# Non-local block in fp32 on one core: tiles grouped by four, another order of the second image's projections

## The chip, the core and the metric

The kernel runs on one core of a Trainium2 chip. The metric is device time in microseconds (us), the median of several executions. The core has a matrix engine (TensorE, "PE" in the profile), VectorE ("DVE"), ScalarE ("ACT"), GpSimd ("POOL") and SyncE ("SP"), which here only starts DMA transfers. TensorE writes into PSUM; the other engines read it from there.

## The reference

`x` has the shape [2, 256, 80, 80] in fp32; an image has n = 6400 positions and 256 channels, and the inner width is 128.

```python
g_x = _proj(x, g_w, g_b).reshape(b, CI, n).transpose(0, 2, 1)
theta_x = _proj(x, theta_w, theta_b).reshape(b, CI, n).transpose(0, 2, 1)
phi_x = _proj(x, phi_w, phi_b).reshape(b, CI, n)
f = jnp.einsum('bnc,bcm->bnm', theta_x, phi_x)
f_div_C = jax.nn.softmax(f, axis=1)
y = jnp.einsum('bnm,bmc->bnc', f_div_C, g_x)
y = y.transpose(0, 2, 1).reshape(b, CI, h, w)
W_y = _proj(y, W_w, W_b)
return W_y + x
```

The softmax runs over n for each m. So the 6400 scores of a given m can be a row of one partition, and the sum over n that divides them can be put into g instead.

## The kernel before, in words

**Tiles.** 128 values of m are a tile T: 50 tiles for each image, 100 in all, numbered 0 to 99 (`LAST`). For its tile the kernel computes the scores (128 rows of 6400), the row maximum, the exponentials and their sum, the reciprocal of the sum (`inv_sum`), g times that, and then adds the tile's product of g and exponentials to `y_sum` (128 x 6400), which is complete after the 50 tiles of an image. Then eight output strips of 800 columns are W times `y_sum`, plus bias and x.

**Precision.** Scores and products are computed as three matmuls on rounded parts (`fp32r`): a value is split into a high part, rounded by ScalarE, and a low part, value minus high part, subtracted by VectorE or GpSimd. So for each 512 columns there are hi by lo, lo by hi and hi by hi, all at line 452. The high parts of the exponentials are `probs_hi` (ScalarE, line 571), the low parts `probs_lo` (GpSimd, line 657), each in pieces of 1024 or 2048 columns.

**Steps.** A tile has seven steps of 1024 columns (the last 256). A step of scores fills a PSUM pair of banks `pair` (two buffers), a step of products a pair `y_pair` (two buffers). VectorE empties both: scores with a running maximum (line 754), products as an addition to `y_sum` (line 770). In the same stretch of time TensorE takes products of tile T - 2 and scores of tile T in turns, step by step. ScalarE has the exponential of a whole tile (line 602) between the roundings.

**Groups and projections.** `GROUP` = 2 tiles share one load of x (`x_group`, line 335) and one projection: phi from rounded parts of x (`x_hi` of ScalarE line 577, `x_lo` of GpSimd line 663; matmuls of line 467) and g in fp32 (line 471). It stands ahead of products step 4 (`PROJ_AT`) of the tile before the group. VectorE empties it (`g_full` 703, `phi_lo` 706), with ScalarE for `phi_hi`. The reciprocal (line 743) is called inside the function that drains scores, at step 3 (`RECIP_AT`). Then come `g_scaled` and `g_hi` on ScalarE and `g_lo` on GpSimd (line 675).

**theta.** It is computed for an image at once, in eight strips of 800 columns, in fp32 (line 543), from x in a ring of six stage slots (`STAGES`), a block of 400 KB each; two blocks of 400 columns are a strip. ScalarE takes the high part, VectorE the low one (`theta_lo`, line 790). In the head the strips of image 0 go through `y_pair`, with scores of tile 0 between them; for image 1 all eight stand in a row in `pair` between tiles 49 and 50. The same ring serves the output strips: a block of x comes in as the residual, the output is added into it (line 728) and it goes out; four blocks of the last image come early into `spare`, memory over `theta_lo`.

**What sets the order.** Each engine runs its own program in order and waits for counts of the others. The function `walk` gives the order of TensorE and VectorE (both call it with their own actions) and the numbers of the uses of `pair`; ScalarE, GpSimd and SyncE have their order written out by hand, with the counts as waits. A fp32 matmul instruction (theta, g, outputs) stands in the trace as several records: a theta strip is four instructions and eight records ("x8").

## Time and profile before

| | |
|---|---|
| median of 3 runs | 1905.46 us (1903.44 to 1906.69) |
| profiled execution, its own time | 1906.26 us |
| its span in the trace | 1904.5 us |
| mean granted TensorE clock | 0.998 |
| TensorE busy | 1887.8 us (99%) |
| TensorE weight loads (beside the matmuls) | 1555.6 us (82%) |
| VectorE | 1647.9 us (87%) |
| GpSimd | 1560.7 us (82%) |
| ScalarE | 1305.7 us (69%) |

Busy time is the time in which an instruction of the engine ran. The span is that of the profiled execution, from its first to its last instruction, and its own time is some 1.8 us longer. The three engines beside TensorE have breaks in every tile; what counts is whether TensorE ever waits for one of them.

### The profile page before, as it was taken

What the parts mean: (1) busy time and instruction counts of PE and PEld (TensorE: products, weight loads), DVE (VectorE), ACT (ScalarE), POOL (GpSimd) and SP (SyncE); (2) the same over time, 40 slices, a digit from 0 to 9 for tenths busy, and PEclk for the clock granted to TensorE, in tenths of its full rate; (3) what the DMA queues carried; (4) which work ended last, traced back from release to release, by engine and by line L of the source; (5) the groups of instructions that cost most, each with busy time, mean ns of one, the idle gap of its engine ahead of it and who ended that gap; (6) DMA issues with size and microseconds to landing.
All of it is one profiled execution on the core that took longest, in us unless ns stands there. A gap on an engine that the chain in (4) does not pass through costs nothing.

```text
span 1904.5 us, 23574 instructions
## 1 busy us (share of the span) xinstructions
PE 1887.8 (99%) x8760; PEld 1555.6 (82%) x8760; DVE 1647.9 (87%) x2500; ACT 1305.7 (69%) x923; POOL 1560.7 (82%) x558
## 2 busy tenths in 40 slices
PE   8999999999999999999999999999999999999998
PEld 5888888888888888888777888888888888888885
DVE  3888888888888888888688888888888888888887
ACT  2777677677677677677555767767767767777762
POOL 0888888888888888888466888888888888888884
PEclk9999999999999999999999999999999999999999
DMA  6000000000000000000452000000000000000106
GB/s 213 12 7 6 12 7 6 12 6 6 12 6 7 12 6 7 12 6 6 144 162 74 7 12 6 6 12 6 6 12 7 6 12 6 6 12 6 58 1 224
DMA packets 39184, 54.52 MB, mean 29 GB/s; under 512 B 2720, under 2 KB 37024, under 8 KB 39072
## 3 DMA queue, kind: packets, MB, share of 16 engines
q1 hardware_dynamic: 38640, 52.96, 8.7%
q8 instruction: 70, 1.15, 0.3%
q14 instruction: 42, 0.34, 0.1%
q10 hardware_dynamic: 432, 0.07, 0.0%
HBM read 39.91 MB, written 13.11 MB: 28 GB/s over the span
## 4 chain that ended last, share of the span: by engine, by line
PE 97%; ACT 1%; POOL 1%; DVE 0%; DMA 0%; issue 0%; SPq 0%; DVEq 0%
PE y_pair L452 44%; PE pair L452 44%; PE pair L487 2%; PE pair L471 2%; PE pair L467 2%; PE pair L543 1%; PE y_pair L543 1%; POOL probs_lo L657 0%; DMA stage<-in_x_dram 0%; ACT scores L602 0%; ACT probs_hi L571 0%; DVE scores L754 0%; DVE y_sum L770 0%; ACT theta_hi L614 0%; DVE theta_lo L790 0%
## 5 line engine op out<-in xcount | busy, mean ns | idle before, releaser
L657 POOL TENSOR_TENSOR probs_lo<-scores,probs_hi 128x2048 fp32r<-128x2048 f32 (+2 forms) x403 | 1455.5, 3637 | 225.9 <-ACT probs_hi L571 225.9
L754 DVE TENSOR_SCALAR_CACHE_REDUCE scores<-pair 128x1024 f32<-128x1024 f32 (+1 forms) x696 | 771.6, 1109 | 67.6 <-PE pair L452 2.2
L770 DVE TENSOR_TENSOR y_sum<-y_pair,y_sum 128x1024 f32<-128x1024 f32 (+1 forms) x686 | 760.6, 1109 | 60.7 <-PE y_pair L452 6.3
L571 ACT ACTIVATE probs_hi<-scores 128x2048 fp32r<-128x2048 f32 (+2 forms) x404 | 615.6, 1526 | 198.8 <-PE y_pair L452 195.6
L602 ACT ACTIVATE scores<-scores,neg_max 128x6400 f32<-128x6400 f32 x100 | 565.8, 5658 | 57.8 <-DVE neg_max L780 57.8
L452 PE MATMUL y_pair<-probs_hi,g_lo 128*128 128x512 f32 (+1 forms) x1300 | 408.3, 389 | 2.7 <-POOL probs_lo L657 1.3
L452 PE MATMUL pair<-theta_hi,phi_lo 128*128 128x512 f32 (+1 forms) x1293 | 398.7, 383 | 2.7 <-DVE phi_lo L706 1.9
L452 PE MATMUL y_pair<-probs_lo,g_hi 128*128 128x512 f32 (+1 forms) x1300 | 399.9, 383 | 0.0
L452 PE MATMUL y_pair<-probs_hi,g_hi 128*128 128x512 f32 (+1 forms) x1300 | 399.1, 382 | 0.0
L452 PE MATMUL pair<-theta_lo,phi_hi 128*128 128x512 f32 (+1 forms) x1293 | 397.0, 382 | 0.0
L452 PE MATMUL pair<-theta_hi,phi_hi 128*128 128x512 f32 (+1 forms) x1293 | 396.2, 382 | 0.0
L452 PEld LDWEIGHTS y_pair<-probs_lo,g_hi 128*128 128x128 f32 x1300 | 244.1, 188 | 52.3
L452 PEld LDWEIGHTS pair<-theta_hi,phi_lo 128*128 128x128 f32 x1293 | 243.4, 188 | 51.4 <-DVE phi_lo L706 2.3
L452 PEld LDWEIGHTS y_pair<-probs_hi,g_hi 128*128 128x128 f32 x1300 | 244.4, 188 | 48.5
L452 PEld LDWEIGHTS pair<-theta_hi,phi_hi 128*128 128x128 f32 x1293 | 243.6, 188 | 47.2
L452 PEld LDWEIGHTS pair<-theta_lo,phi_hi 128*128 128x128 f32 x1293 | 243.5, 188 | 47.1
L452 PEld LDWEIGHTS y_pair<-probs_hi,g_lo 128*128 128x128 f32 x1300 | 234.2, 189 | 46.1 <-POOL probs_lo L657 2.4
L592 ACT ACTIVATE g_scaled<-g_full,inv_sum 128x128 f32<-128x128 f32 x100 | 40.4, 404 | 263.2 <-DVE inv_sum L743 263.2
L663 POOL TENSOR_TENSOR x_lo<-x_group,x_hi 128x512 fp32r<-128x512 f32 x50 | 65.3, 1305 | 39.3 <-ACT x_hi L577 39.3
L675 POOL TENSOR_TENSOR g_lo<-g_scaled,g_hi 128x128 fp32r<-128x128 f32 x100 | 46.8, 468 | 53.7 <-ACT g_hi L596 53.7
L706 DVE SCALAR_TENSOR_TENSOR phi_lo<-pair,bias_phi,phi_hi 128x256 fp32r<-128x256 f32 x50 | 24.2, 485 | 38.9 <-ACT phi_hi L582 38.9
L754 DVE DVE_READ_ACCUMULATOR scores<-pair 128x1 f32 x696 | 57.7, 83 | 0.0
(48 smaller groups left out, 626.2 us busy)
## 6 DMA issues: line engine op xcount, KB each, us to landing
stage<-in_x_dram SPq DMA_DIRECT2D x56, 400.0 KB, 4.1
x_group<-in_x_dram SPq DMA_DIRECT2D x50, 256.0 KB, 2.8
out_dram<-stage SPq DMA_DIRECT2D x24, 400.0 KB, 3.1
spare<-in_x_dram SPq DMA_DIRECT2D x4, 800.0 KB, 6.8
...
```

The costliest lines, as they stand in the source:

```text
L452: last = nc.tensor.matmul(into[:, at - start(j):at - start(j) + width], stationary[:, :], moving[:, at:at + width], start=i == 0, stop=i = ...
L467: nc.tensor.matmul(into[:, 0:GCOLS], stationary[:, k, :], moving[:, k, :], start=i == 0 and k == 0, stop=i == len(parts) - 1 and k == KC - 1)
L471: last = nc.tensor.matmul(into[:, BANK + t * CI:BANK + (t + 1) * CI], x_group[:, k, t * P:(t + 1) * P], w_g[:, k, :], start=k == 0, stop=k ...
L487: last = nc.tensor.matmul(halves[n % 2][:, h, :], w_out[:, o * P:(o + 1) * P], y_sum[:, at:at + HALF], start=True, stop=True)
L571: nc.scalar.activation(probs_hi[:, first:last], scores[U % 2][:, first:last], ACT.Copy).then_inc(hi_ready, 1)
L592: nc.scalar.activation(g_scaled[:, :], g_of(U), ACT.Copy, scale=inv_sum[q][:, :])
L602: nc.scalar.activation(scores[q][:, :], scores[q][:, :], ACT.Exp, bias=neg_max[q][:, :], accum_out=row_sum[q][:, :]).then_inc(exp_done, 1)
L657: nc.gpsimd.tensor_tensor(probs_lo[q][:, first:last], scores[q][:, first:last], probs_hi[:, first:last].bitcast(f32), ALU.subtract).then_i ...
L663: nc.gpsimd.tensor_tensor(x_lo[:, :, :], x_group[:, :, :], x_hi[:, :, :].bitcast(f32), ALU.subtract).then_inc(x_ready, 1)
L675: nc.gpsimd.tensor_tensor(g_lo[U % 2][:, :], g_scaled[:, :], g_hi[U % 2][:, :].bitcast(f32), ALU.subtract).then_inc(g_ready, 1)
L754: nc.vector.tensor_scalar(columns_of(scores[T % 2], j), made[:, 0:end(j) - start(j)], 0.0, None, ALU.add, ALU.max, accum_out=step_max[T % ...
L770: made = nc.vector.tensor_tensor(columns_of(y_sum, j), products_of, columns_of(y_sum, j), ALU.add)
```

## The change

1. `GROUP` becomes 4, with groups of 2, 4, 4, ..., 4, 2 tiles (tiles 0-1, 2-5, ..., 94-97, 98-99): 26 projections and group loads instead of 50. The first group isn't loaded but read from stage slot 0, so the block that overwrites that slot waits for projection 0. The loads of `bias_phi` and `bias_g` go from ScalarE's to SyncE's queue.
2. Head: theta strip 1 comes before projection 0, scores of tile 0 start a strip later, projection 1 comes after the scores of tile 1.
3. The reciprocal is called by `walk`, ahead of products step 3, instead of inside the draining of scores step 3.
4. Tile 0, as before only tile 99, has its first piece in two halves, and VectorE subtracts one of the low parts.
5. Middle: theta of image 1 stands among and behind the products of tile 48, which have no scores beside them; the scores of tile 50 stand beside the products of tile 49, with output strips 0 to 2; strips 3 to 7 stand beside the scores of tile 51, where no products are.
6. End: the high parts of columns 3072 on of tile 98 go to `tail_hi`, memory over `x_hi`, `x_lo` and `x_group`, which nobody reads after the last projection; the last addition is made in two halves, with a last transfer of 200 KB for the second.

The core of the diff:

```diff
...
-    GROUP = 2
-    GROUPS = B * TILES // GROUP
+    GROUP = 4
+    GROUPS = B * TILES // GROUP + 1
...
+        TAIL_HI = 3 * PAIR
+        assert (N - TAIL_HI) * 4 <= place[0] - tail_hi_at
+        tail_hi = sb("tail_hi", [P, N - TAIL_HI], f32r, over=tail_hi_at)
...
+        FINE = (0, LAST)
+        HALVES = ((0, BANK), (BANK, PAIR))
         def pieces(U):
             if U == LAST:
-                return LAST_PIECES
-            return tuple((start(steps[0]), end(steps[-1])) for steps in CHUNK_STEPS)
+                return HALVES + tuple((start(j), end(j)) for j in range(1, STEPS))
+            whole = tuple((start(steps[0]), end(steps[-1])) for steps in CHUNK_STEPS)
+            return HALVES + whole[1:] if U in FINE else whole
...
+        def probs_hi_of(U, first, last):
+            if U == LAST - 1 and first >= TAIL_HI:
+                return tail_hi[:, first - TAIL_HI:last - TAIL_HI]
+            return probs_hi[:, first:last]
+        def group_of(T):
+            return (T + 2) // GROUP
+        def first_of(G):
+            return max(0, G * GROUP - 2)
+        def tiles_of(G):
+            return min(first_of(G + 1), LAST + 1) - first_of(G)
...
+        def walk(theta, project, score, products, output, close, invert, low):
+            def period(T):
+                for j in range(STEPS):
+                    if j == PROJ_AT and T + 1 <= LAST and T + 1 == first_of(group_of(T + 1)):
+                        project(group_of(T + 1))
+                    if j == RECIP_AT:
+                        invert(T - 1)
+                    products(T - 2, j)
+                    score(T, j)
+                close(T)
             theta(0, 0)
+            theta(0, 1)
             project(0)
             step = 0
-            for j in range(1, STRIPS):
+            for j in range(2, STRIPS):
                 theta(0, j)
-                while strips_before_step(step) <= j:
+                while strips_before_step(step) < j:
                     score(0, step)
                     step += 1
             for j in range(step, STEPS):
                 score(0, j)
             close(0)
-            for T in range(1, LAST + 3):
-                own, _, multiplies = runs(T)
-                if T == TILES:
-                    for i in range(STRIPS):
-                        theta(1, i)
-                for j in range(STEPS):
-                    if j == PROJ_AT and own and T % GROUP == GROUP - 1 and T < LAST:
-                        project((T + 1) // GROUP)
-                    if T == TILES + 2:
-                        for i in OUTPUT_BEFORE.get(j, ()):
-                            output(0, i)
-                    if multiplies:
-                        products(T - 2, j)
-                    if own:
-                        score(T, j)
-                    if T == TILES + 1:
-                        for i in OUTPUT_AFTER.get(j, ()):
-                            output(0, i)
-                    if is_last(T):
-                        for i in range(strips_after(j - 1) if j else 0, strips_after(j)):
-                            output(B - 1, i)
-                close(T)
+            for j in range(STEPS):
+                if j == STEPS - 2:
+                    invert(0)
+                score(1, j)
+            close(1)
+            low(0)
+            project(1)
+            for T in range(2, TILES):
+                period(T)
+            U = TILES - 2
+            for j in range(4):
+                products(U, j)
+            invert(U + 1)
+            theta(1, 0)
+            theta(1, 1)
+            products(U, 4)
+            theta(1, 2)
+            theta(1, 3)
+            products(U, 5)
+            products(U, 6)
+            for i in range(4, STRIPS):
+                theta(1, i)
+            for j in range(STEPS):
+                products(U + 1, j)
+                if j in (2, 4, 6):
+                    output(0, j // 2 - 1)
+                score(TILES, j)
+            close(TILES)
+            for j in range(STEPS):
+                if j in (0, 1, 3, 4, 6):
+                    output(0, 3 + (0, 1, 3, 4, 6).index(j))
+                if j == RECIP_AT:
+                    invert(TILES)
+                score(TILES + 1, j)
+            close(TILES + 1)
+            for T in range(TILES + 2, LAST + 1):
+                period(T)
+            for j in range(STEPS):
+                if j == STEPS - 3:
+                    invert(LAST)
+                if j == STEPS - 2:
+                    low(LAST)
+                products(LAST - 1, j)
+            for j in range(STEPS):
+                products(LAST, j)
+                for i in range(strips_after(j - 1) if j else 0, strips_after(j)):
+                    output(B - 1, i)
...
                 n = u - STAGES
+                if n == 0:
+                    sp.wait_ge(pair_filled, projection(0) + 1)
...
             sp.dma_start(w_theta[:, :, :], theta_wT.rearrange("(k p) c -> p k c", p=P)).then_inc(theta_weights_in, 16)
             load_theta(0, 0)
             load_theta(0, 1)
-            load_group(0)
             sp.dma_start(w_phi[:, :, :], phi_wT.rearrange("(k p) c -> p k c", p=P)).then_inc(weights_in, 16)
             sp.dma_start(w_g[:, :, :], g_wT.rearrange("(k p) c -> p k c", p=P)).then_inc(weights_in, 16)
+            sp.dma_start(bias_phi[:, :], phi_b.rearrange("(p a) -> p a", a=1)).then_inc(weights_in, 16)
+            sp.dma_start(bias_g[:, :], g_b.partition_broadcast(P)).then_inc(weights_in, 16)
             for i in range(2, BLOCKS):
                 load_theta(0, i)
+                if i == STAGES + 3:
+                    load_group(1)
...
+            sp.wait_ge(final_added, 2)
+            sp.dma_start(outf[B - 1, :, 0, N - STRIP:N].rearrange("p (h c) -> p h c", h=2),
+                         stage[:, s:s + 2, 0, :]).then_inc(stage_out[s], 16)
+            sp.wait_ge(final_added, 3)
+            sp.dma_start(outf[B - 1, :, 1, N - STRIP:N - HALF], stage[:, s, 1, :]).then_inc(stage_out[s + 1], 16)
+            sp.wait_ge(final_out, 16)
...
+                if U == LAST - 1 and first >= TAIL_HI:
+                    act.wait_ge(pair_filled, projection(GROUPS - 1) + 1)
+                elif U >= 1:
+                    act.wait_ge(y_filled, (U - 1) * STEPS + step_of(last - 1) + 1)
+                nc.scalar.activation(probs_hi_of(U, first, last), scores[U % 2][:, first:last],
+                                     ACT.Copy).then_inc(hi_ready, 1)
...
+            softmax_head(0)
+            scale_g(0, 0)
+            round_hi(0, 2)
+            round_phi(1)
+            round_hi(0, 3)
+            round_hi(0, 4)
+            for T in range(2, TILES):
+                period(T)
+            U = TILES - 1
+            softmax_head(U)
+            theta(1, 0)
+            scale_g(U, U % 2)
+            round_hi(U, 1)
+            theta(1, 1)
+            round_hi(U, 2)
+            theta(1, 2)
+            theta(1, 3)
+            round_hi(U, 3)
+            for j in range(4, STRIPS):
+                theta(1, j)
+            for U in (TILES,):
+                softmax_head(U)
+                scale_g(U, U % 2)
+                softmax_rest(U)
...
+                    if b == B - 1 and j == STRIPS - 1:
+                        for h in range(2):
+                            nc.vector.scalar_tensor_tensor(out=columns[:, h, :], in0=halves[n % 2][:, h, :],
+                                                           scalar=bias_out[:, o:o + 1], in1=columns[:, h, :],
+                                                           op0=ALU.add, op1=ALU.add).then_inc(final_added, 1)
+                        continue
...
-                if j == RECIP_AT and T >= 1:
-                    invert_sum(T - 1)
...
-                if U == LAST - 1 and j == STEPS - 3:
-                    invert_sum(LAST)
-                if U == LAST - 1 and j == STEPS - 2:
-                    tail_lo_part()
...
```

TensorE, where the second image's theta stands (`w_theta`); `y_pair` rows are products, `pair<-theta` rows scores. The kernel before:

```order
L452 MATMUL pair<-theta_hi,phi_lo_73 128x256
L452 MATMUL pair<-theta_lo,phi_hi_71 128x256
L452 MATMUL pair<-theta_hi,phi_hi_71 128x256
L543 MATMUL pair<-stage,w_theta 128x400 x32
L452 MATMUL y_pair<-probs_hi,g_lo_80 128x512 x2
L452 MATMUL y_pair<-probs_lo_62,g_hi_78 128x512 x2
L452 MATMUL y_pair<-probs_hi,g_hi_78 128x512 x2
L452 MATMUL pair<-theta_hi,phi_lo_74 128x512 x2
L452 MATMUL pair<-theta_lo,phi_hi_72 128x512 x2
L452 MATMUL pair<-theta_hi,phi_hi_72 128x512 x2
L452 MATMUL y_pair<-probs_hi,g_lo_80 128x512 x2
```

All 32 instructions of the eight strips stand in one row between the last score step of tile 49 and the first products step of tile 48. In the changed kernel:

```order
L501 MATMUL y_pair<-probs_hi,g_lo_81 128x512 x2
L501 MATMUL y_pair<-probs_lo_62,g_hi_79 128x512 x2
L501 MATMUL y_pair<-probs_hi,g_hi_79 128x512 x2
L594 MATMUL pair<-stage,w_theta 128x400 x8
L501 MATMUL y_pair<-probs_hi,g_lo_81 128x512 x2
L501 MATMUL y_pair<-probs_lo_62,g_hi_79 128x512 x2
L501 MATMUL y_pair<-probs_hi,g_hi_79 128x512 x2
L594 MATMUL pair<-stage,w_theta 128x400 x8
L501 MATMUL y_pair<-probs_hi,g_lo_81 128x512 x2
L501 MATMUL y_pair<-probs_lo_62,g_hi_79 128x512 x2
L501 MATMUL y_pair<-probs_hi,g_hi_79 128x512 x2
```

Four products steps of tile 48 stand ahead of the first two strips, which are followed by step 4, two strips more and step 5; no score step is between them.

VectorE in a tile with a projection, where the products of step 3 are added to `y_sum`. The kernel before:

```order
L770 TENSOR_TENSOR y_sum<-y_pair,y_sum 128x1024
L754 TENSOR_SCALAR scores_61,step_max_83<-pair 128x1024
L770 TENSOR_TENSOR y_sum<-y_pair,y_sum 128x1024
L743 RECIPROCAL inv_sum_88<-row_sum_86 128x1
L754 TENSOR_SCALAR scores_61,step_max_83<-pair 128x1024
L703 TENSOR_TENSOR g_full_76<-pair,bias_g 128x128 x2
L706 SCALAR_TENSOR_TENSOR phi_lo_74<-pair,bias_phi,phi_hi_72 128x256
```

The reciprocal stands behind that addition. In the changed kernel:

```order
L859 TENSOR_TENSOR y_sum<-y_pair,y_sum 128x1024
L848 TENSOR_SCALAR scores_61,step_max_84<-pair 128x1024
L840 RECIPROCAL inv_sum_89<-row_sum_87 128x1
L859 TENSOR_TENSOR y_sum<-y_pair,y_sum 128x1024
L848 TENSOR_SCALAR scores_61,step_max_84<-pair 128x1024
L793 TENSOR_TENSOR g_full_76<-pair,bias_g 128x128 x4
L797 SCALAR_TENSOR_TENSOR phi_lo_74<-pair,bias_phi,phi_hi_72 128x512
```

It moved ahead of the addition, and the emptying of the projection is twice as wide (four tiles of g, 512 columns of phi).

## Rows read from the trace of the kernel before

**Rows 1.** Chain that ended last, share of the span by engine.

```profile
PE 97%; ACT 1%; POOL 1%; DVE 0%; DMA 0%; issue 0%; SPq 0%; DVEq 0%
```

**Rows 2.** Waits of TensorE: line, releaser: us in all, times, longest.

```profile
PE pair L467 <- POOL w_phi_lo L668: 2.1, 1, 2.1
...
PE pair L452 <- DVE phi_lo L706: 1.9, 1, 1.9
...
PE pair L452 <- DVE theta_lo L790: 0.8, 1, 0.8
PE pair L487 <- DVE scores L754: 0.7, 1, 0.7
PE pair L543 <- DVE scores L754: 0.6, 1, 0.6
```

**Rows 3.** Timeline of TensorE, two tiles: start us, length us, line, operation, out<-in.

```profile
487.71 0.63 PE L452 MATMUL y_pair<-probs_hi,g_lo 128*128 128x512 f32 x2
...
504.77 0.63 PE L452 MATMUL y_pair<-probs_hi,g_lo 128*128 128x512 f32 x2
...
515.68 0.40 PE L467 MATMUL pair<-x_hi,w_phi_lo 128*128 128x256 f32 x2
...
516.39 1.06 PE L471 MATMUL pair<-w_g,x_group 128*128 128x128 f32 x8
517.20 0.71 PE L452 MATMUL y_pair<-probs_hi,g_lo 128*128 128x512 f32 x2
...
523.49 0.63 PE L452 MATMUL y_pair<-probs_hi,g_lo 128*128 128x512 f32 x2
```

**Rows 4.** Timeline of all engines, 505 to 519 us.

```profile
505.96 1.30 POOL L663 TENSOR_TENSOR x_lo<-x_group,x_hi 128x512 fp32r<-128x512 f32 x1
...
507.22 9.94 POOL L657 TENSOR_TENSOR probs_lo<-scores,probs_hi 128x2048 fp32r<-128x2048 f32 x3
...
512.96 0.62 PE L452 MATMUL y_pair<-probs_hi,g_lo 128*128 128x512 f32 x2
...
515.66 0.15 DVE L743 RECIPROCAL inv_sum<-row_sum 128x1 f32<-128x1 f32 x1
...
518.43 4.63 POOL L657 TENSOR_TENSOR probs_lo<-scores,probs_hi 128x2048 fp32r<-128x2048 f32 x1 [0.86 <-ACT probs_hi L571]
```

**Rows 5.** Groups by form: busy us, mean ns, idle before.

```profile
L657 POOL TENSOR_TENSOR probs_lo<-scores,probs_hi 128x1024 fp32r<-128x1024 f32 x104 | 250.4, 2409 | 115.6 <-ACT probs_hi L571 115.6
```

**Rows 6.** DMA issued at 5.5 us: queue, KB, us to landing.

```profile
stage<-in_x_dram SPq DMA_DIRECT2D x1, 400.0 KB, 7.0
```

**Rows 7.** Windows: stretch, then PE, PEld, DVE, ACT, POOL, clock, DMA share, GB/s.

```profile
9.00:12.00 3.00, 1.41 (x4) 0.47 (x3) 0.51 (x1) 1.86 (x3) 1.51 (x2) 1.00 1.08 388
58.00:62.00 4.00, 4.00 (x13) 3.12 (x13) 2.86 (x7) 3.52 (x2) 4.00 (x2) 0.64 0.00 0
```

**Rows 8.** Timeline of TensorE, head.

```profile
20.94 0.92 PE L452 MATMUL pair<-theta_hi,phi_lo 128*128 128x512 f32 x2
...
22.62 2.85 PE L543 MATMUL y_pair<-stage,w_theta 128*128 128x400 f32 x8
25.00 0.93 PE L452 MATMUL pair<-theta_hi,phi_lo 128*128 128x512 f32 x2
...
61.06 0.63 PE L452 MATMUL y_pair<-probs_hi,g_lo 128*128 128x512 f32 x2
```

**Rows 9.** DMA issued at 18.9 us.

```profile
stage<-in_x_dram SPq DMA_DIRECT2D x1, 400.0 KB, 3.2
```

**Rows 10.** Timeline of TensorE, outputs of the first image.

```profile
962.00 3.10 PE L487 MATMUL pair<-y_sum,w_out 128*128 128x400 f32 x8
964.63 0.92 PE L452 MATMUL y_pair<-probs_hi,g_lo 128*128 128x512 f32 x2
```

**Rows 11.** Timeline of GpSimd and TensorE, end.

```profile
1853.38 13.38 POOL L657 TENSOR_TENSOR probs_lo<-scores,probs_hi 128x2048 fp32r<-128x2048 f32 x4 [1.35 <-ACT probs_hi L571]
...
1862.64 0.73 PE L452 MATMUL y_pair<-probs_hi,g_lo 128*128 128x512 f32 x2 [1.34 <-POOL probs_lo L657]
```

226 lines of the change are left out of this document (109 added, 117 removed).

## The prediction, made before the changed kernel ran

> **What bounds the kernel now.** I read the chain of waits first: 97% of it lies on TensorE [rows 1], so only what shortens TensorE's own stream of matmuls, or a wait in it, can move the time. The list of who waited for whom says how little waiting there is: TensorE stands for 2.1 us for the low part of w_phi, 1.9 for phi_lo, 0.8 for theta_lo, and 0.7 and 0.6 where outputs and the second theta begin [rows 2]. The timeline of two tiles in the steady part shows that there is none there. A tile takes 504.77 - 487.71 = 17.06 us without a projection and 523.49 - 504.77 = 18.72 with one, so a projection costs 1.66 [rows 3]. From products step 3 at 512.96 [rows 4] to the projection at 515.68 stand 12 matmuls of 512 columns, 0.227 each. The other engines matter only where they could come too late.
>
> **Groups of four.** Today 50 projections run, one for two tiles. After it there are 26, 24 of four tiles and 2 of two. Of the 1.66 us, the six matmuls of 256 columns take 516.39 - 515.68 = 0.71 (0.118 each), the g part 0.81, and 0.14 is slower matmuls behind them [rows 3]. The projection of four tiles has six of 512 columns, 6 x 0.227 = 1.36, and eight more passes for g at 0.11, so 1.71; with the 0.14 that is 3.21. Two old ones are 3.32, so 0.11 for each group of four, 24 x 0.11 = 2.6 us saved. Bounds: nothing if a 512-wide one costs two of 256, 4 us if only one 0.14 is paid and the g passes run at 0.10.
> The Trainium skill bears on this ("TensorE: Matmul & The Clock Gate", section "Back-to-back issue gap"): at full clock a matmul takes its columns over 2.4 GHz plus about 2.5 ns. By that, as an estimate, merging saves only the six times 2.5 ns, 0.4 us over 24 groups instead of 1.4, and the sum would be 1 us smaller. The rows show 118 and 227 ns, 9 ns for each pair, and I go by them.
> What comes with a group is twice as wide and must stay hidden. The drain of the projection: DVE and ACT need about 0.9 us more after it, but the buffer is wanted only after two products and one score step, 3 x 1.36 = 4.1 us later, and the longer projection gives ACT its 1.5 us for the rounding in front. GpSimd's x_lo is the near thing. Now x_lo (1.30) stands ahead of a rounding of 2048 columns that starts at 507.22 and takes 4.64, to 511.86; products step 3 needs it at 512.96 [rows 4]. An x_lo of 1024 elements a partition takes 2.41 by the other subtractions of that width [rows 5], up to 2 x 1.30 = 2.60, 1.1 to 1.3 more: all of the 1.1 of slack. But the reciprocal now stands ahead of the y_sum addition of step 3 instead of behind it. Today it runs at 515.66, and GpSimd's rounding of steps 1 and 2, at the end of its chain, starts at 518.43 after idling 0.86 [rows 4]. One addition earlier is 1.25 us, which moves g, the rounding and GpSimd forward by as much. So I price this at nothing, with 1.2 us to spare; without the earlier reciprocal it is the second rival below.
>
> **The head.** The first group is read from the first block of x instead of a load of its own, and the second theta strip comes before the first projection. Today the fourth block, issued at 5.5, takes 7.0 us [rows 6] and lands at 12.5, and the DMA engines move 388 GB/s there [rows 7]. 256 KB less ahead of it is 0.67 us: 11.8. Theta strip 1 then ends at 13.2 (half a strip, 1.35), the projection at 14.8 (1.52 at full clock), strip 2 at 17.5 (2.69). Today strip 2 ends at 20.94 [rows 8]: 3.4 earlier, from the 2.1 us wait for w_phi_lo, the low clock behind it and the shorter load. One thing is given back: the block that overwrites stage slot 0 now waits for projection 0, issues at 15.0 and lands 3.2 later [rows 9], at 18.2, and strip 3 wants it at 17.5: 0.7 lost. Net 2.7 saved; between 1.5 and 4, since the order of landings in the first 9 us isn't certain.
> From there to products step 1 of tile 0, today at 61.06, are 40.1 us [rows 8]. Five strips, the scores of two tiles, a projection and one products and one score step are 13.4 + 8.5 + 8.5 + 1.7 + 2.7 = 34.8, so 5.3 are lost: the 1.9 and the 0.8, and some 1.8 at 1.2 GHz, the granted clock being 0.64 in the 4 us from 58 on [rows 7]. After the change projection 1 stands behind the scores of tile 1, so no score step waits for phi_lo. New waits: four score steps of tile 0 now follow each other behind theta strip 7, and VectorE, which has theta_lo before the first, is late by 1.2; the score step after projection 1 waits for its drain, about 0.85, behind the subtraction that VectorE takes over (0.9); products step 1 waits for GpSimd's 2048-wide rounding, about 1.1. With 0.5 for refills that is 3.6 lost, 1.7 saved, if the clock stays up. Bounds 0 and 3.
>
> **The middle.** Second-image theta stands among the products of tile 48. A strip of 8 passes in an unhindered place takes 25.00 - 22.62 = 2.38 to the next start [rows 8], an output strip among other work 964.63 - 962.00 = 2.63 [rows 10]: 0.25 for the wait on VectorE, in eight strips 2.0; with 0.7 and 0.6 [rows 2] today's loss is 3.3. After it the theta waits go (the first strip stands behind four products steps, and ACT has done the exp by then). Products alone, steps 0 to 3 of tile 48, turn two buffers faster than VectorE empties them, about 0.2 twice. Three output strips beside the scores of tile 50: 0.25 each. The first output of tile 51 comes right behind a 256-wide score step, as the 0.7 wait did: 0.9. Tile 51 then has sixteen uses of two PSUM buffers in a row with no products between them: 1.0 if only four wait, 4.0 if all do; I take 1.9, since VectorE's round trip is longer than the 1.35 of a fill by only 0.1 to 0.2. Sum 4.0, so 0.6 lost, between 0.5 gained and 3 lost. The residual blocks for strips 5 to 7 are there about 2.6 us early at 3 to 4 us a transfer.
>
> **The tail.** Rounding columns 3072 on of tile 98 into dead memory frees ACT from two waits, but not by itself GpSimd, whose rounding runs back to back from 1853.38 and releases TensorE at 1862.64 after a wait of 1.34 [rows 11]. Here too the earlier reciprocal pulls that start forward by 1.25, and only with the dead memory can ACT keep ahead of it. So that wait shrinks to about 0.3: 1.0 saved. The last addition becomes two halves and the last store two transfers of 200 KB, the first of which goes out while the second half is still added. No row shows such a split; a block of 400 KB takes 3.2 [rows 9], and I take 0.2 saved, between a 0.2 loss for a second fixed cost and 0.4 gained. Together 1.2, between 0 and 2.
>
> **Sum.** 2.6 + 2.7 + 1.7 - 0.6 + 1.2 = 7.6. The profiled execution took 1906.3 (span 1904.5, 1.8 around it), which gives 1898.7. That execution stands 0.8 above the median of the runs, well inside their spread of 3.2, so I keep 1898.7.
>
> **Rivals.**
> 1. The clock falls in the head again. The waits of 0.85 and 1.1 stand close together, and today the clock fell behind the 1.9 us wait; a single 0.8 did not bring it down. Price 1.8 as today: 1900.5.
> 2. GpSimd is late in each group: the reciprocal does not bring its chain forward. Then products step 3 waits 0.0 to 0.25 and pays 0.1 for the refill, 23 times: up to 8 us, 1906.7, no change. Against it: today g waits for exactly that reciprocal.
> 3. The slower end: the residual blocks of strips 5, 6 and 7 in tile 51. Each is loaded only when a store has landed, five strips go out in 23 us instead of some 35, and nothing but outputs and scores shares the two buffers, so a late block stops TensorE. It decides from 2.6 us of lateness on. If stores take 6 and loads 9 us instead of 3 and 4 under that traffic, three strips lose 5 each: 15 us, 1906.3 - 7.6 + 15 = 1913.7.
> 4. The change does not do what it says in the steady part: a merged projection costs as much as two (2.6 off) and the second order of the middle costs its upper bound (2.4 off): 1903.7. The rows make both at once unlikely.
> 5. More is gained: the head's blocks land a microsecond earlier and tile 51 loses only its 1.0: 1896.5.
>
> **How the numbers follow.** The forecast has 0.58, rival 1 0.16, rival 2 0.06, rival 3 0.05, rival 4 0.05, rival 5 0.10. A measurement of this kernel tells 0.2%, 3.8 us, from no change; faster is below 1901.7. The forecast's own range is 1896.8 to 1901, nearly all faster; rival 1 is faster in three of four; rival 5 wholly: 0.57 + 0.12 + 0.10, with a small part of 4: 0.80. Slower is rival 3 with a little of 2: 0.06. Same is the rest, 0.14. The range 1894 to 1903.9 leaves out rivals 2 and 3, half of 4, and some on the low side.
>
> **What would show it.** Tiles with a projection of four at 20.27 us and plain ones at 17.06; no wait of TensorE for GpSimd in the steady part, and the reciprocal before the y_sum addition by 1.2 us; theta strip 2 done near 17.5 and strip 3 late by 0.7; TensorE's waits for VectorE in tile 51 near 3 us; the wait at products step 3 of tile 98 nearly gone. The forecast is wrong if the projection's drain or x_lo shows up as a wait in each group, or if the head gains less than 2 us in all.

## The result and the profile after

The changed kernel takes 1895.35 us (median of 5 runs, 1894.96 to 1897.44); the kernel before took 1905.52 in the runs beside them (1903.44 to 1906.69). The ratio is 0.995, with a 95% interval of 0.9939 to 0.9961: 10.2 us faster. The forecast was 1898.7, so the sign was right and the gain, 6.8 against 1905.52, a third short of the measured one; the time lies in the range of 1894.0 to 1903.9 and below the forecast case's own range of 1896.8 to 1901. The profiled execution took 1895.12, with a span of 1893.2, 11.3 less than before.

| | before | after |
|---|---|---|
| span | 1904.5 | 1893.2 |
| TensorE busy | 1887.8 (99%) | 1880.9 (99%) |
| VectorE busy | 1647.9 | 1647.0 |
| GpSimd busy | 1560.7 | 1556.0 |
| mean granted clock | 0.998 | 1.0 |

The chain that ended last, and the list of what TensorE waited for, in the changed kernel (engine and line, releaser: us in all, times, longest), beside [rows 1, 2]:

```profile
PE 98%; DVE 1%; ACT 1%; DMA 0%; POOL 0%; SPq 0%; issue 0%; DVEq 0%
...
PE y_pair L594 <- DMA stage<-in_x_dram: 2.3, 3, 1.5
PE y_pair L501 <- DVE y_sum L859: 1.7, 1, 1.7
...
PE pair L536 <- DVE stage L825: 0.7, 1, 0.7
PE y_pair L501 <- POOL probs_lo L750: 0.6, 1, 0.6
PE pair L501 <- DVE scores L848: 0.5, 1, 0.5
PE pair L501 <- DVE phi_lo L797: 0.4, 1, 0.4
```

Part of the gain is the clock. Of 56 runs of the kernel before, taken beside the experiments below, six had a mean granted clock of 1.000 and took 1903.3 to 1903.7; the 43 with 0.998 have a median of 1906.26. The changed kernel's five had 1.000, one of them 0.999. So about 8 of the 10.2 us stand when the clock stays up in both.

The waits for w_phi_lo (2.1) and phi_lo (1.9) are gone or small. Next, tiles in the steady part, TensorE's timeline; the first two rows are step 4 of products a tile apart, then the parts of a projection of four tiles, and the last row is the same step behind it:

```profile
866.89 0.61 PE L501 MATMUL y_pair<-probs_hi,g_lo 128*128 128x512 f32 x2
...
883.95 0.61 PE L501 MATMUL y_pair<-probs_hi,g_lo 128*128 128x512 f32 x2
...
901.01 0.61 PE L516 MATMUL pair<-x_hi,w_phi_lo 128*128 128x512 f32 x2
...
902.38 1.95 PE L520 MATMUL pair<-w_g,x_group 128*128 128x128 f32 x16
...
904.08 0.71 PE L501 MATMUL y_pair<-probs_hi,g_lo 128*128 128x512 f32 x2
```

A plain tile is 883.95 - 866.89 = 17.06, as before. With the projection it is 904.08 - 883.95 = 20.13 up to here, and 20.22 from tile to tile, since the matmuls right behind the projection run slow. So a projection of four costs 20.22 - 17.06 = 3.16, against 2 x 1.66 [rows 3].

Cut at the start of each tile's products, the two traces give the gain by stage. With the projections set apart, the 11.4 us by which the last matmul ends earlier divide so:

| stage | forecast | from the two traces |
|---|---|---|
| 24 groups of four | 2.6 | 24 x 0.16 = 3.8 |
| head, up to the products of tile 3 | 4.4 | 6.3 |
| middle, products of tile 47 to those of tile 51 | -0.6 | 0.3 |
| end, behind the products of tile 98 | 1.2 | 0.9 |

The head, TensorE's timeline, and the windows that answer to [rows 7] (clock third from the end):

```profile
9.57 2.95 PE L594 MATMUL y_pair<-stage,w_theta 128*128 128x400 f32 x8 [1.51 <-DMA stage<-in_x_dram]
12.05 0.71 PE L516 MATMUL pair<-x_hi,w_phi_lo 128*128 128x256 f32 x2
...
13.97 2.85 PE L594 MATMUL y_pair<-stage,w_theta 128*128 128x400 f32 x8
17.44 2.92 PE L594 MATMUL y_pair<-stage,w_theta 128*128 128x400 f32 x8 [0.62 <-DMA stage<-in_x_dram]
...
9.00:12.00 3.00, 2.43 (x7) 1.44 (x8) 1.05 (x1) 0.33 (x2) 0.74 (x1) 1.00 0.84 318
58.00:62.00 4.00, 4.00 (x20) 3.30 (x19) 3.60 (x5) 3.97 (x3) 4.00 (x2) 1.00 0.03 6
```

Theta strip 1 ends at 12.05, not 13.2, and strip 3 waits 0.62 for its block, 0.7 forecast. From 58 to 62 us the granted clock is 1.00 where it was 0.64.

### The profile page after: what moved, and what is told of

It is laid out like the page before. It is cut to its first block, busy times and chain, and to the rows that moved or that the text cites. A ratio compares the mean times of both kernels' runs of the same rounds, so it can differ in the third digit from the quotient of the medians.

```text
span 1893.2 us, 23126 instructions
## 1 busy us (share of the span) xinstructions
PE 1880.9 (99%) x8616; PEld 1544.0 (82%) x8616; DVE 1647.0 (87%) x2479; ACT 1305.1 (69%) x876; POOL 1556.0 (82%) x534
## 3 DMA queue, kind: packets, MB, share of 16 engines
q1 hardware_dynamic: 32000, 52.56, 8.6%
## 4 chain that ended last, share of the span: by engine, by line
PE 98%; DVE 1%; ACT 1%; DMA 0%; POOL 0%; SPq 0%; issue 0%; DVEq 0%
PE y_pair L501 45%; PE pair L501 44%; PE pair L536 2%; PE pair L520 2%; PE pair L516 2%; PE pair L594 1%; PE y_pair L594 1%; DMA stage<-in_x_dram 0%; ACT scores L660 0%; POOL probs_lo L750 0%; DVE y_sum L859 0%; ACT probs_hi L623 0%; DVE scores L848 0%; DVE probs_lo L834 0%; DVE stage L825 0%
## 5 line engine op out<-in xcount | busy, mean ns | idle before, releaser
L750 POOL TENSOR_TENSOR probs_lo<-scores,probs_hi 128x2048 fp32r<-128x2048 f32 (+3 forms) x401 | 1447.4, 3630 | 272.7 <-ACT probs_hi L623 272.6
L623 ACT ACTIVATE probs_hi<-scores 128x2048 fp32r<-128x2048 f32 (+3 forms) x403 | 612.4, 1522 | 262.5 <-PE y_pair L501 259.3
L501 PE MATMUL y_pair<-probs_hi,g_lo 128*128 128x512 f32 (+1 forms) x1293 | 402.0, 386 | 2.3 <-DVE y_sum L859 1.7
L757 POOL TENSOR_TENSOR x_lo<-x_group,x_hi 128x1024 fp32r<-128x1024 f32 (+1 forms) x25 | 59.2, 2368 | 27.1 <-ACT x_hi L634 27.1
L793 DVE TENSOR_TENSOR g_full<-pair,bias_g 128x128 f32<-128x128 f32 x100 | 22.2, 284 | 45.4 <-PE pair L520 45.4
```

Source lines behind the costliest of these rows:

```text
L501: last = nc.tensor.matmul(into[:, at:to], stationary[:, :], moving[:, at:to], start=i == 0, stop=i == len(parts) - 1)
L623: nc.scalar.activation(probs_hi_of(U, first, last), scores[U % 2][:, first:last], ACT.Copy).then_inc(hi_ready, 1)
L750: nc.gpsimd.tensor_tensor(probs_lo[q][:, first:last], scores[q][:, first:last], probs_hi_of(U, first, last).bitcast(f32), ALU.subtract).th ...
L757: nc.gpsimd.tensor_tensor(x_lo[:, :, columns], x_of(G), x_hi[:, :, columns].bitcast(f32), ALU.subtract).then_inc(x_ready, 1)
```

## The experiments

Twelve kernels were run. Each diff shows the core of an edit; "..." marks what is left out. Expected figures of 1892 to 1897 for the first eight are spans of the profiled execution, which stand in a column of their own. "Last matmul" is its end in the profiled execution against 1888.63 in the changed kernel. Kernels with the same head differ by up to 0.7 in when tile 0's products begin, as the first blocks land earlier or later, so smaller differences in the head say nothing. The medians come from different sets of runs, in which the kernel before had 1905.52 to 1906.45; differences of a few tenths between them say nothing either.

| kernel | median us (lowest to highest, runs) | span | last matmul |
|---|---|---|---|
| changed | 1895.35 (1894.96 to 1897.44, 5) | 1893.2 | 0 |
| e_groups2 | 1901.35 (1900.03 to 1904.62, 10) | 1902.2 | +9.2 |
| e_recip_late | 1901.71 (1900.86 to 1902.95, 10) | 1899.7 | +6.3 |
| e_middle_old | 1895.75 (1895.56 to 1895.95, 4) | 1894.2 | +0.7 |
| e_tail_plain | 1896.53 (1896.38 to 1896.70, 4) | 1894.7 | +0.5 |
| e_own_load | 1895.18 (1894.88 to 1896.07, 4) | 1893.6 | +0.6 |
| e_project_first | 1895.60 (1895.46 to 1896.27, 4) | 1893.9 | +0.9 |
| e_score_early | 1895.03 (1894.65 to 1895.94, 4) | 1893.0 | 0.0 |
| e_proj1_inside | 1901.30 (1900.27 to 1902.31, 10) | 1900.4 | +6.8 |
| e_bias_late | 1894.63 (1894.17 to 1895.17, 5) | 1892.4 | -0.6 |
| best1 | 1893.90 (1893.36 to 1894.90, 5) | 1891.5 | -2.0 |
| best2 | 1894.10 (1893.70 to 1894.54, 5) | 1891.8 | -1.5 |
| b_recip_early (of before) | 1905.41 (1902.49 to 1905.97, 11) | 1904.2 | +11.1 |

### The reciprocal behind the addition again

```diff
-                    if j == RECIP_AT:
-                        invert(T - 1)
                     products(T - 2, j)
+                    if j == RECIP_AT:
+                        invert(T - 1)
                     score(T, j)
```

> The changed kernel with VectorE's reciprocal behind the y_sum addition of step 3 again in the steady part, where the kernel before has it. In the changed kernel the 2048-wide low part behind a group's x_lo ends at 111.57 us and TensorE wants it at 112.89, so there are 1.32 us of slack. Theory 1: the reciprocal moves 1.23 later and GpSimd's chain with it, the slack falls to about 0.1 and TensorE still doesn't wait: the same time within 0.5 us. Theory 2 (the rival of the prediction): GpSimd gets up to 0.25 late in each group and TensorE pays that and 0.1 for the refill in 24 groups, up to 8 us, with a wait of products for the low part in each group. Theory 3: the reciprocal did not set the start of GpSimd's chain at all, and the slack stays at 1.3.

It lost 6.4 us of the 10.2. GpSimd and TensorE in a group, first the changed kernel (the 9.94 are three roundings; the first, of 2048 columns, ends at 111.57), then this one:

```profile
104.56 2.41 POOL L757 TENSOR_TENSOR x_lo<-x_group,x_hi 128x1024 fp32r<-128x1024 f32 x1
106.94 9.94 POOL L750 TENSOR_TENSOR probs_lo<-scores,probs_hi 128x2048 fp32r<-128x2048 f32 x3
...
112.89 0.61 PE L501 MATMUL y_pair<-probs_hi,g_lo 128*128 128x512 f32 x2
```

```profile
106.10 2.44 POOL L757 TENSOR_TENSOR x_lo<-x_group,x_hi 128x1024 fp32r<-128x1024 f32 x1
108.48 9.93 POOL L750 TENSOR_TENSOR probs_lo<-scores,probs_hi 128x2048 fp32r<-128x2048 f32 x3
...
110.38 0.61 PE L501 MATMUL y_pair<-probs_hi,g_lo 128*128 128x512 f32 x2
...
113.21 0.73 PE L501 MATMUL y_pair<-probs_hi,g_lo 128*128 128x512 f32 x2
```

(The row at 110.38 is step 2, the one at 113.21 step 3.) x_lo starts 1.54 later; 0.21 of that is the head, so the reciprocal moved it 1.33. The first rounding now ends at 113.16, and step 3, due at 110.38 + 2.72 = 113.10, starts at 113.21 with a slow first matmul (0.73 for 0.61). Each group costs 0.225 more: the difference grows from 0.21 at the products of tile 3 to 5.39 at those of tile 95, in 23 groups. Another 0.9 is lost at the end. Theory 2, the second rival of the prediction, is what happens without the early reciprocal: the step starts 0.11 late and pays 0.12 for the slow first matmul, inside the rival's price of 0.0 to 0.25 and 0.1 for the refill. Theory 1 took 1.23 of 1.32 for enough; the shift was 1.33. The wait list shows no row for it: a matmul of 512 columns stands in the trace as 0.39 long while the next starts 0.227 behind it, and this overlap hides a delay of a tenth.

### Groups of two again

```diff
-    GROUPS = B * TILES // GROUP + 1
+    GROUPS = B * TILES // 2
-            return (T + 2) // GROUP
+            return T // 2
-            return max(0, G * GROUP - 2)
+            return 2 * G
...
```

(Left out: tiles 52 and 53 get a projection of their own among the scores of tile 51.)

> The changed kernel with groups of two tiles throughout (50 projections again), all else kept. Theory 1: grouping is worth what the two traces show for a group of four, 3.16 us instead of 2 x 1.66, 0.16 in each of 24 groups, 3.8 in all, and nothing else hangs on it; the span becomes 1893.2 + 3.8 = 1897.0, between 1896.7 and 1897.4, with products of tile 3 starting about as before. Theory 2, the forecast's price: 0.11 in each group, 2.6 in all, and the rest of the gain sits in the stages; the span becomes 1895.8. Under either, a tile with a projection takes 18.72 us and one without 17.06.

The tiles are as both theories said, and from the products of tile 3 to those of tile 95 it loses 3.66 = 23 x 0.16: theory 1's price for a group. But the kernel loses 5.6 in the head besides, which neither theory had. Products step 1 of tile 0, in this kernel, with the windows of both places where the clock fell:

```profile
58.42 0.73 PE L503 MATMUL y_pair<-probs_hi,g_lo 128*128 128x512 f32 x2 [1.85 <-POOL probs_lo L756]
...
11.00:15.00 4.00, 4.00 (x12) 2.54 (x11) 0.00 (x0) 0.79 (x1) 0.00 (x0) 0.57 0.14 54
59.00:63.00 4.00, 4.00 (x12) 3.13 (x11) 1.23 (x1) 3.97 (x3) 4.00 (x2) 0.57 0.00 0
```

In the changed kernel this wait is 0.55. Projection 1 stands a step ahead of it; with two tiles it is 1.5 shorter, and TensorE stands idle for 1.3 of that. So the wide projection is nearly free in the head: it fills a pause that GpSimd's rounding makes anyway. Behind both pauses (2.1 for a block, 1.85 here) the granted clock fell to half; at 0.57 over 4 us each fall costs about 1.7. Not every run has them: five of the ten have a mean clock of 1.000 and take 1900.0 to 1900.7, 4.7 to 5.3 above the changed kernel's median, and the median of all ten is 6.0 above it, not 9.

### The early reciprocal alone, in the kernel before

```diff
-                if j == RECIP_AT and T >= 1:
+                if j == RECIP_AT and T == 1:
                     invert_sum(T - 1)
...
             def products(U, j):
+                if j == RECIP_AT and U <= LAST - 2:
+                    invert_sum(U + 1)
```

> The kernel before, groups of two and all, with one edit: VectorE's reciprocal stands ahead of the y_sum addition of step 3 instead of behind it, from tile 2 on. Theory 1: in the steady part nothing waits for GpSimd before either, so a tile stays at 17.06 and 18.72 us; at the end GpSimd's chain starts 1.2 earlier and the wait of 1.3 for the low part before the seventh step of tile 98 goes, of which 0.9 is left after the wait for VectorE behind it, without any dead memory: the last matmul ends 0.9 earlier, 1905.5 by the runs of 1906.45. Theory 2: the end needed the dead memory or the shifted groups as well, and nothing moves: 1906.45. Theory 3: the early reciprocal is worth the 6 us that taking it out of the changed kernel costs, here too: 1900.5.

Theory 1: the tiles don't change (the distance to the kernel before is 0.66 at the products of tile 55 and of tile 98), and across tile 98 it gains 0.92. GpSimd and TensorE at the end:

```profile
1852.69 12.18 POOL L657 TENSOR_TENSOR probs_lo<-scores,probs_hi 128x2048 fp32r<-128x2048 f32 x3 [0.88 <-ACT probs_hi L571]
...
1861.99 0.73 PE L452 MATMUL y_pair<-probs_hi,g_lo 128*128 128x512 f32 x2
...
1868.74 0.70 PE L452 MATMUL y_pair<-probs_hi,g_lo 128*128 128x512 f32 x2 [1.71 <-DVE y_sum L772]
```

Step 3 of tile 98, which waited 1.34 for the low part [rows 11], no longer waits; the first step of tile 99, which waited 1.3 for VectorE before, waits 1.71. The ratio of the timed runs is 0.9996 (0.9987 to 1.0005), 0.8 us by the medians: too little for the timed runs to tell, plain in the trace. The reciprocal is worth nothing in the steady part with groups of two, and 5.2 there with groups of four.

### The end without dead memory

```diff
-                if U == LAST - 1 and first >= TAIL_HI:
-                    act.wait_ge(pair_filled, projection(GROUPS - 1) + 1)
-                elif U >= 1:
+                if U >= 1:
...
```

(`probs_hi_of` then gives the usual buffer for all columns.)

> The changed kernel without the dead memory: all high parts of tile 98 go to the usual buffer and wait for the products of tile 97 there; reciprocal, first halves and last addition as changed. Theory 1: only with the dead memory can ScalarE keep ahead of GpSimd; without it GpSimd starts on the last two pieces when ScalarE has waited, so most of the 1.3 us wait for the low part before the seventh step of tile 98 comes back, and 0.4 to 0.9 us are lost in all, since the wait for VectorE behind it gets shorter: 1893.6 to 1894.1. Theory 2: the earlier reciprocal alone did it, and this is 1893.2.

Its head is 0.58 later than the changed kernel's, its last matmul 0.54: the end loses nothing. ScalarE and GpSimd in this kernel:

```profile
1842.14 12.19 POOL L745 TENSOR_TENSOR probs_lo<-scores,probs_hi 128x2048 fp32r<-128x2048 f32 x3 [0.87 <-ACT probs_hi L618]
1842.35 1.92 ACT L618 ACTIVATE probs_hi<-scores 128x2048 fp32r<-128x2048 f32 x1 [0.29 <-PE y_pair L499]
...
1846.78 1.28 ACT L618 ACTIVATE probs_hi<-scores 128x1280 fp32r<-128x1280 f32 x1 [2.52 <-PE y_pair L499]
```

ScalarE does wait, 0.29 and 2.52, but the last high part is there at 1848.06 and GpSimd, with 4.6 for each piece, takes it at about 1851.4. Theory 2 holds. Its median is 1.2 above the changed kernel's, though; its span ends 5.6 us behind the last matmul, against 4.6, so the difference is in the last stores. The last three are issued at the same distance from the last matmul as in the changed kernel, to 0.01 us, and land 0.7 to 1.0 later. Why is open.

### The old order of the middle

```diff
+            for i in range(STRIPS):
+                theta(1, i)
+            period(TILES)
+            period(TILES + 1)
+            period(TILES + 2)
...
```

(in place of the written-out order; outputs 0 to 3 in the second of these periods, 4 to 7 in the third.)

> The changed kernel with the middle in the old order: all eight theta strips of the second image between tiles 49 and 50, products of tiles 48 and 49 beside scores of 50 and 51, outputs 0 to 3 in the period of tile 51 and 4 to 7 in that of tile 52. Theory 1: the new order of the middle gained 0.3 us, as the difference of the two traces between products of tile 47 and of tile 51 says once the grouping is taken off, so this one's span is 1893.5. Theory 2 (the prediction): the new order loses 0.6, between 3 lost and 0.5 gained, so this one is 1892.6. Tile 51's scores beside outputs show a wait of TensorE of about 0.7 in the changed kernel; here the waits of 0.7 and 0.6 before the first output and the first theta strip come back.

From the products of tile 47 to those of tile 51 it loses 0.75 to the new order, and its waits there are the expected ones and one more:

```profile
PE pair L521 <- DVE scores L821: 0.7, 1, 0.7
PE pair L579 <- DVE scores L821: 0.6, 1, 0.6
PE pair L579 <- DMA stage<-in_x_dram: 0.3, 1, 0.3
```

So the new order gains 0.3 by the two traces and 0.75 by this run, of which the wait for a block is 0.3. The prediction's loss of 0.6 is refuted by the traces; the medians, 0.4 apart, are too close to tell.

### The head, four edits one by one

A load of its own for the first group, behind the first two blocks, from which projection 0 then reads:

```diff
             load_theta(0, 1)
+            load_group(0)
...
```

> The changed kernel with a load of 256 KB of its own for the first group, behind the first two blocks, instead of reading it from stage slot 0; so the block that overwrites that slot waits for theta strip 0 alone. Theory 1 (the prediction's terms): at 388 GB/s the blocks land 0.67 us later, so theta strip 1 ends at 12.7 instead of 12.05, and the 0.6 us wait of strip 3 for its block goes: within 0.3 us of the changed kernel, 1893.0 to 1893.5. Theory 2: the microsecond by which strip 1 came earlier than forecast is owed to this edit: strip 1 ends at 13.2 and the span is 1893.7 to 1894.2.

Strip 1 starts at 11.04 instead of 9.57 and ends at 13.52 (theory 2 said 13.2); strip 1, the projection and strips 2 and 3 then follow without a pause. So reading the group from the stage slot does bring strip 1 forward, but most of it is given back by the block that waits for the projection: the products of tile 0 begin 0.62 later here, which other heads also do by chance, and the median is 0.2 lower. No gain or loss that can be told.

The first projection ahead of strip 1 (and ScalarE's rounding of phi with it):

```diff
             theta(0, 0)
-            theta(0, 1)
             project(0)
+            theta(0, 1)
...
```

> The changed kernel with the first projection ahead of theta strip 1, on all engines, as before. Strip 0 ends at about 7.5 us, and w_phi_lo is ready at 10.15. Theory 1: TensorE stands 2.6 us for it, the projection runs to 11.7 and strip 1 to 14.2 instead of 13.97 for both, so 0.2 to 0.4 is lost by the wait itself; and the granted clock falls to half behind the pause as in the kernel before, which costs 1.5 to 1.7 more: 1894.9 to 1895.3. Theory 2: the clock stays up, since it stayed up over the 1.5 us wait for a block in the changed kernel: 1893.4 to 1893.6.

TensorE waited 2.13 us for w_phi_lo, to the digit as long as before, and the clock stayed up (row of the projection; window behind it, clock 1.00):

```profile
11.28 0.50 PE L516 MATMUL pair<-x_hi,w_phi_lo 128*128 128x256 f32 x2 [2.13 <-POOL w_phi_lo L762]
...
12.00:16.00 4.00, 4.00 (x20) 2.71 (x19) 0.92 (x3) 0.59 (x2) 0.00 (x0) 1.00 0.46 140
```

The loss is 0.9 in the trace and 0.25 by the medians: theory 2, with more lost by the pause than it said. The same wait stood ahead of a fall of the clock in the kernel before and not here; the length of a wait alone does not decide.

Scores of tile 0 a strip earlier:

```diff
-                while strips_before_step(step) < j:
+                while strips_before_step(step) <= j:
```

> The changed kernel with the scores of tile 0 a theta strip earlier, as before. Theory 1: scores step 0 stands behind strip 2 and hides the 0.6 us wait of strip 3 for its block; one more change from fp32 to rounded matmuls costs 0.31, three instead of four score steps follow strip 7, which spares 0.75, but step 5 waits for theta_lo of strip 7, 0.98 as before: 0.1 faster, 1892.9 to 1893.3. Theory 2: putting scores a strip later is what gained the half microsecond that the forecast missed at this place: 1893.7 or more.

Nearer to theory 1: equal to 0.02 us in the trace although its third block landed 0.47 later (10.00 for 9.53), 0.3 lower by the medians. Putting the scores later did not gain anything.

Projection 1 among the scores of tile 1 (ScalarE then rounds phi ahead of the 2048-wide high part):

```diff
             for j in range(STEPS):
-                if j == STEPS - 2:
+                if j == PROJ_AT:
                     invert(0)
+                    project(1)
                 score(1, j)
             close(1)
             low(0)
-            project(1)
...
```

> The changed kernel with projection 1 (four tiles) ahead of scores step 4 of tile 1, as before, and not behind the scores; ScalarE rounds phi right after g. Theory 1 (the prediction's reason): a score step waits for phi_lo behind the exponential of tile 0, 1.9 us as before, and the granted clock falls to half there, 1.6 more: 1896 or so. Theory 2: the projection is twice as long, so phi_lo is there at 50.4, before scores step 6 wants its buffer at 51.6; no wait and no fall of the clock, 1893.2 to 1894.

Both theories fell. No score step waited for phi_lo, and yet, with the 0.5 by which its head was behind already taken off, it lost 5.2 by the first step of products and 6.3 by the second. Rows of this kernel: GpSimd, VectorE, TensorE, then the window (clock 0.52):

```profile
52.56 9.54 POOL L750 TENSOR_TENSOR probs_lo<-scores,probs_hi 128x2048 fp32r<-128x2048 f32 x2 [1.78 <-ACT probs_hi L623]
...
54.27 3.37 DVE L834 TENSOR_TENSOR probs_lo<-scores,probs_hi 128x512 fp32r<-128x512 f32 x1
...
57.74 1.19 PE L501 MATMUL y_pair<-probs_hi,g_lo 128*128 128x512 f32 x2 [5.00 <-issue]
...
56.00:63.00 7.00, 5.25 (x12) 4.12 (x13) 2.87 (x2) 6.11 (x3) 7.00 (x3) 0.52 0.01 2
```

and the same subtraction in the changed kernel, in the head and at the end, with GpSimd's next instruction behind the first and the one ahead of the second:

```profile
50.50 0.68 DVE L834 TENSOR_TENSOR probs_lo<-scores,probs_hi 128x512 fp32r<-128x512 f32 x1
51.49 9.20 POOL L750 TENSOR_TENSOR probs_lo<-scores,probs_hi 128x2048 fp32r<-128x2048 f32 x2 [1.19 <-ACT probs_hi L623]
...
1854.51 1.30 POOL L750 TENSOR_TENSOR probs_lo<-scores,probs_hi 128x512 fp32r<-128x512 f32 x1 [0.75 <-ACT probs_hi L623]
1855.09 1.26 DVE L834 TENSOR_TENSOR probs_lo<-scores,probs_hi 128x512 fp32r<-128x512 f32 x1
```

VectorE empties the projection in the middle of its score steps, so its own low part comes at 54.27, while GpSimd is in the first of two roundings, from 52.56 to 57.09. It takes 3.37 us: it ends 0.55 behind the end of GpSimd's instruction. Alone, with GpSimd idle until 51.49, it took 0.68. At the end of the changed kernel it takes 1.26 and again ends 0.55 behind the GpSimd instruction that was running when it came. The Trainium skill ("SBUF — State Buffer", section "SBUF: two separate sides") says that VectorE, with two inputs in SBUF, and GpSimd hold a shared pair of ports exclusively, and that whoever starts first has it for the whole instruction while the other stands. This trace agrees: 3.37 = 2.82 of waiting and 0.55 of work. TensorE stood for 5.0 us, and the granted clock is 0.52 over the 7 us from 56 on, the longest low stretch in any profile here.

### The small load in the queue

```diff
-            sp.dma_start(bias_g[:, :], g_b.partition_broadcast(P)).then_inc(weights_in, 16)
             for i in range(2, BLOCKS):
                 load_theta(0, i)
+                if i == STAGES - 1:
+                    sp.dma_start(bias_g[:, :], g_b.partition_broadcast(P)).then_inc(bias_g_in, 16)
...
```

> The changed kernel with one edit: the load of bias_g (one row spread over 128 partitions, 64 KB written) goes behind the first six blocks of x in SyncE's queue and has its own semaphore. In the changed kernel the loads land at 6.54 us (w_g), 6.75 (bias_phi), 8.36 (bias_g) and 9.53 (third block), and in the flow a block takes 1.04. Theory 1: this small load holds the queue for 1.6 to 1.9 us, so the third block lands at 7.7, theta strip 1 starts there instead of 9.57 and the first projection at 10.2, bounded by w_phi_lo at 10.15, instead of 12.05: 1.6 to 1.9 gained up to the products of tile 0, 1893.5 by the runs of 1895.35, unless the clock falls. Theory 2: the gap before the third block is the latency of a queue that starts up, whatever stands in it; bias_g last moves nothing: 1895.35.

Strip 1 starts at 8.20 instead of 9.57, and the projection at 10.86 instead of 12.05. The third block is issued at 4.25 us behind bias_g in the changed kernel, at 3.76 without it here (KB, us to landing; the changed kernel first):

```profile
bias_g<-in_g_b_dram SPq DMA_DIRECT2D x1, 64.0 KB, 4.6
...
stage<-in_x_dram SPq DMA_DIRECT2D x1, 400.0 KB, 5.3
```

```profile
stage<-in_x_dram SPq DMA_DIRECT2D x1, 400.0 KB, 4.4
```

It landed at 8.16 instead of 9.53, 1.4 earlier; the fourth to sixth block landed 0.9 earlier. So 64 KB ahead of them put the blocks off by about as much as a block of 400 KB takes in the flow (1.04); in its new place bias_g landed 0.19 behind the sixth block. Theory 1 in kind, smaller than it said. At the products of tile 0 the gain is 0.9, since strip 3 then waited 0.86 for its block, and 0.7 in the median. That second wait is what the next kernel hides.

### Two versions that beat both

best1 has the edit above, ScalarE's rounding of w_phi ahead of strip 0, and this order in the head, behind strips 0, 1 and the projection:

```diff
+            theta(0, 2)
+            score(0, 0)
+            theta(0, 3)
+            theta(0, 4)
+            score(0, 1)
+            score(0, 2)
+            for j in range(5, STRIPS):
+                theta(0, j)
+            for j in range(3, STEPS):
+                score(0, j)
```

> As the run before, with two more edits: ScalarE rounds w_phi ahead of theta strip 0, and the head's order is strips 0, 1, projection, strip 2, scores 0, strips 3, 4, scores 1, 2, strips 5, 6, 7, scores 3 to 6. Theory 1: rounding w_phi earlier lets the projection start 0.2 sooner; scores 0 hides the wait of strip 3 for its block (0.6), and one change from fp32 to rounded matmuls fewer gains 0.3: 1.0 us better than the run before. Theory 2: three strips in a row need the y_pair buffer of the strip before last 2.4 us after it was filled, ScalarE and VectorE take 0.93 and 1.05 and their start for it, and TensorE waits for them there by as much as it gains: no better than the run before.

1893.90, ratio to the kernel before in the runs beside it 0.9935 (0.9923 to 0.9948), 1.45 below the changed kernel by the medians and 2.0 by the last matmul. The products of tile 0 begin 1.3 earlier than in the run before, near theory 1's 1.0, but from two parts, not three: the projection starts 0.23 earlier, and the wait of strip 3, idle for 0.86 and 1.10 from start to start, is gone. The change between kinds of matmuls that is spared gains nothing, as the run of best2 shows. The three strips in a row run as one (8.22 for 24 passes), without a pause.

best2 adds, at the end:

```diff
+            for j, strips in enumerate(((), (0,), (), (1, 2), (), (3, 4), (5, 6, 7))):
                 products(LAST, j)
+                for i in strips:
```

> As the run before, with the outputs of the second image in pairs at the end: products 0, 1, strip 0, products 2, 3, strips 1, 2, products 4, 5, strips 3, 4, products 6, strips 5 to 7. In the changed kernel the first products behind an output strip run 0.31 us slow, five times; here three times. Theory 1: 0.6 less up to the last matmul, and the last store as before: 0.6 better. Theory 2: strips closer together are bound by VectorE (1.05 for an addition against 1.35 for a fill) or by the stores at the end, which queue: no better, or worse by up to 1 us.

Theory 2: 0.2 slower than best1, 0.5 by the last matmul (0.4 of it at the end). Output strips in best2, a pair, and one strip alone in best1:

```profile
1864.28 5.76 PE L540 MATMUL pair<-y_sum,w_out 128*128 128x400 f32 x16
1869.58 0.94 PE L505 MATMUL y_pair<-probs_hi,g_lo 128*128 128x512 f32 x2
```

```profile
1862.78 2.85 PE L540 MATMUL pair<-y_sum,w_out 128*128 128x400 f32 x8
1865.15 0.94 PE L505 MATMUL y_pair<-probs_hi,g_lo 128*128 128x512 f32 x2
```

A pair takes 5.30 until the products behind it start, one strip alone 2.37: the second costs 2.93. Its eight passes of 0.336 are 2.69; the other 0.24 stand where it needs the buffers that VectorE is still emptying. The 0.31 for a change between kinds of matmuls, which theory 1 counted, is not saved, because it is not lost: the first rounded matmul behind a strip takes 0.31 longer to the next start, but the last pass of the strip, just ahead of it, takes 0.03 instead of 0.336.

## Why the prediction was right, and where it was off

**Groups of four.** Right in kind, the term too small: 0.16 a group, not 0.11. The parts: six matmuls of 512 columns take 1.36 and the sixteen g passes 1.70, together what was forecast (3.07); but the slower matmuls behind cost 0.10, not 0.14. The 0.05 missed in a group counts 24 times. By the 2.5 ns a matmul of the Trainium skill ("TensorE: Matmul & The Clock Gate", section "Back-to-back issue gap") the merging of the phi matmuls alone would give, as an estimate, 0.4 us in 24 groups; the two traces give 12 x 0.119 - 6 x 0.227 = 0.066 for a group, 1.6 in 24. The measured number holds.

**The cover for x_lo.** Right, and the step on which most hung: the prediction said that "without the earlier reciprocal it is the second rival below", and e_recip_late is that rival, 6.4 us. The slack was forecast at 1.2 and is 112.89 - 111.57 = 1.32. The drain of the wide projection did not show in the steady part, as said.

**The head.** The step that missed most: 6.3 for 4.4. In its first half theta strip 1 was to end at 13.2 and ended at 12.05, since the queue was priced by its rate alone (256 KB less, 0.67). The third block landed at 9.53, in the kernel before at 11.46. e_own_load, which brings the 256 KB back, lands it at 11.00, so they stand for 1.0 to 1.5 and not 0.67, as heads of one order differ by up to 0.5 here; the other 0.5 of the 1.9 is no more than that spread. The give-back by slot 0 was right (0.62 idle, 0.8 from start to start, for 0.7). In the second half 3.6 us of new waits were summed, and TensorE lost about 2.4: 0.76 for 1.2 before the fourth score step in a row, 0.59 for 0.85 behind projection 1, 0.83 for 1.1 at products step 1. Each was a quarter to more than a third shorter than summed; why is open.

**The clock.** Rival 1 did not come: 1.00 all through. But the reason given, that a pause of 0.8 does not bring the clock down and one of 1.9 does, is not enough: it stayed up behind 2.13 in e_project_first, and fell behind 2.1 and 1.85 in e_groups2. What decides was not tested. That no fall came was the forecast, but its reason does not carry it, so part of this is luck: the kernel before had two falls in its profiled execution, of some 1.7 each, and none or almost none in six of 56 runs.

**The middle.** The sign was wrong: 0.3 gained for 0.6 lost. What was lost can be counted by taking each matmul from its start to the next start against one of its width in a steady stretch (0.227 for 512 columns, 0.336 for an fp32 pass of 400). From the products of tile 47 to those of tile 51, projections set apart, the changed kernel loses 3.6 in this count, for 4.0 forecast. In tile 51 the gap before its first strip is 0.88, called 0.9, and the rest 1.8, called 1.9; the outputs beside tile 50 lose 0.18 each, not 0.25. The kernel before loses 3.9, and it was priced at 3.3: that is the term that was wrong. Its two waits stand in the list with 0.7 and 0.6 [rows 2], which is idle time, and cost 0.87 and 0.78 from start to start. The prediction gave the same wait 0.9 in the new order and 0.7 in the old. The row of tile 51 shows both sizes: idle 0.72, and 967.32 - 966.33 = 0.99 to the next start, where 0.12 is usual.

```profile
966.33 0.28 PE L501 MATMUL pair<-theta_hi,phi_hi 128*128 128x256 f32 x1
967.32 2.93 PE L536 MATMUL pair<-y_sum,w_out 128*128 128x400 f32 x8 [0.72 <-DVE stage L825]
```

**The end.** The size was right (0.9 for 1.2), half the reason was wrong. That "only with the dead memory can ACT keep ahead of it" is refuted by e_tail_plain: ScalarE waits and is still in time. The reciprocal does all of it, in the kernel before too. What is left of the wait moved to VectorE, 1.7 ahead of tile 99's products, where it was 1.3. The last addition in two halves: the span ends 4.6 behind the last matmul, 4.4 before; no gain of 0.2.

**Rivals.** The second is what e_recip_late shows. The fourth didn't come: a merged projection saves 0.16, and the middle gains. The third, late residual blocks in tile 51, didn't come: no wait of TensorE or VectorE for a block there. The fifth had the right direction: the fourth block did land 1.2 earlier than forecast (10.58 for 11.8), but tile 51 did not lose only its 1.0. Its 1896.5 is still 1.2 above the measured time.
